# Row sums copied off PSUM by ScalarE, and the causal diagonal applied after the exponential

## What was changed

It does four things in the attention part. The sums' matmul moves behind the products with V of its group, and ScalarE copies bank 6 to SBUF at the start of the next group, so that the bank is free from then. VectorE takes the reciprocals from that copy, one group later, around and behind the adds of the group in which the multiply stood, and multiplies last. The mask matmuls go; GpSimd multiplies the 128x128 diagonal blocks of both heads (128x256 elements) by 1 or exp(-50) in the ring, and the products with V and the adds of such a tile wait for that. GpSimd's weight splits are spread one to a group.

```diff
@@ scores
-                                         start=ph == 0, stop=ph == 2 and not diag)
-                if diag:
...
-                            ins = eng.matmul(out[h][:, cols], k.mask[i][hp, :],
-                                             k.ident[hp, :], start=False, stop=i == 1)
+                                         start=ph == 0, stop=ph == 2)
@@ av, add
-                q.wait_ge(t["exp"], T + 1)
+                q.wait_ge(*ready(T))
@@ sums
-                free[6] = (t["rec"], 4 * n + 4)
+                free[6] = (t["sumsb"], n + 1)
@@ tensor_body
-                    if ended(u, g) >= 0:
-                        sums(ended(u, g))
                     if 40 * u + g:
                         av(40 * u + 2 * g - 2)
                         av(40 * u + 2 * g - 1)
+                    if ended(u, g) >= 0:
+                        sums(ended(u, g))
@@ scalar_body
+            def keep_sums(n):
+                q.wait_ge(t["ogl"], n)
+                q.wait_ge(t["sum"], n + 1)
+                eng.activation(rs, k.bank[6], AF.Copy).then_inc(t["sumsb"], 1)
...
+                    if g and ended(u, g - 1) >= 0:
+                        keep_sums(ended(u, g - 1))
@@ vector_body
             def reciprocal(n, c):
-                q.wait_ge(t["ogl"], n)
-                q.wait_ge(t["sum"], n + 1)
-                eng.reciprocal(rs[:, c * 128:(c + 1) * 128],
-                               k.bank[6][:, c * 128:(c + 1) * 128]
-                               ).then_inc(t["rec"], 1)
+                q.wait_ge(t["sumsb"], n + 1)
+                piece = rs[:, c * 128:(c + 1) * 128]
+                eng.reciprocal(piece, piece).then_inc(t["rec"], 1)
...
-                    n, m = ended(u, g), ended2(u, g)
+                    m = ended2(u, g)
                     add(40 * u + 2 * g)
-                    if n >= 0:
-                        reciprocal(n, 0)
-                        reciprocal(n, 1)
                     if m >= 0:
+                        reciprocal(m, 0)
+                        reciprocal(m, 1)
+                    add(40 * u + 2 * g + 1)
+                    if m >= 0:
+                        reciprocal(m, 2)
+                        reciprocal(m, 3)
                         multiply(m)
-                    add(40 * u + 2 * g + 1)
-                    if n >= 0:
-                        reciprocal(n, 2)
-                        reciprocal(n, 3)
@@ pool_body
+            def mask(T):
+                off = (TILES[T % 40][1] - 4 * TILES[T % 40][0]) * 128
+                block = ring[T % RING].rearrange("p (h c) -> p h c", h=2)[
+                    :, :, off:off + 128]
+                q.wait_ge(t["const"], 16)
+                q.wait_ge(t["exp"], T + 1)
+                eng.tensor_tensor(block, block,
+                                  k.mask.unsqueeze(1).broadcast_to([128, 2, 128]),
+                                  ALU.mult
+                                  ).then_inc(t["masked"], 1)
...
+                    for j in (2 * g, 2 * g + 1):
+                        if TILES[j][1] >= 4 * TILES[j][0]:
+                            mask(40 * u + j)
-                        for L in range(a, b)[0:2] if g == first else range(a, b)[2:]:
+                    for L in range(FIRST.get(u, 0), FIRST.get(u + 1, 0)):
+                        i = L - FIRST[u]
+                        if g == (12 + i if u == 0 else i // 2 if u == 7 else i):
                             split_slice(L)
```

More of the change, by code:

```diff
@@ L75, in setup @@
         k.w_in[n] = nc.dram_tensor("W" + n, shape, F32, kind="ExternalInput").ap()
-    k.aux_in = nc.dram_tensor("aux", [128, 320], F32, kind="ExternalInput").ap()
+    k.aux_in = nc.dram_tensor("aux", [128, 128], F32, kind="ExternalInput").ap()
     k.y_out = nc.dram_tensor("y", [SEQS, S, D], F32, kind="ExternalOutput").ap()
@@ L91, in sb @@
         return nc.alloc_sbuf_tensor(name, shape, dtype).ap()
-    k.mask = [sb(f"mask{i}", [128, 128], BF16) for i in range(2)]
-    k.ident = sb("ident", [128, 64], BF16)
+    k.mask = sb("mask", [128, 128], F32)
     k.ones_f = sb("ones_f", [128, 64], F32)
@@ L104, in setup @@
               "xsplit", "wcold", "wsplit", "vproj", "vevac", "qkproj", "qkhi", "qklo",
-              "score", "exp", "acc", "av", "sum", "rec", "onf", "ogh", "ogl",
+              "score", "exp", "masked", "acc", "av", "sum", "sumsb", "rec", "onf", "ogh", "ogl",
               "pacc", "pout", "pin", "puse", "pter", "ptr", "pcast",
@@ L438, in acc_no, with masked_no, ready @@
             return 36 * u + TILE0[qt] - qt + max(kc, 1)
+        def masked_no(T):
+            u, j = divmod(T, 40)
+            return 16 * u + sum(kc >= 4 * qt for qt, kc in TILES[:j + 1])
+        def ready(T):
+            qt, kc = TILES[T % 40]
+            return (t["masked"], masked_no(T)) if kc >= 4 * qt else (t["exp"], T + 1)
         def ended(u, g):
@@ L480, in load_x @@
                 s, tc = divmod(X, TC)
-                if X == 1:
-                    q.wait_ge(t["fill"], 7)
                 q.wait_ge(t["xsplit"], 2 * (X - 1))
@@ L507, in store @@
                               ).then_inc(t[f"og{n % 2}"], 16)
-            eng.dma_start(out=xs[1][:, 0:320], in_=k.aux_in).then_inc(t["const"], 16)
+            eng.dma_start(out=k.mask, in_=k.aux_in).then_inc(t["const"], 16)
             load_x(0)
@@ L603, in scores @@
                 out = [k.bank[2 * (T % 2) + h] for h in range(2)]
-                diag = kc >= 4 * qt
                 for ph, (a, b) in enumerate(((0, 0), (0, 1), (1, 0))):
@@ L642, in sums @@
                 q.wait_ge(*free[6])
-                q.wait_ge(t["fill"], 7)
+                q.wait_ge(t["fill"], 4)
                 for h in range(2):
@@ L711, in scalar_body @@
                     pump(gens[u // 8], prep_steps(u, g))
+            keep_sums(4 * NU - 1)
         def vector_body(eng):
@@ L721, in vector_body @@
             eng.memset(k.epsc, 1e-5).then_inc(t["fill"], 1)
[L722 to L725, removed]
             def split_slice(L):
@@ L767, in add @@
                     q.wait_ge(t["sum"], n - 1)
-                    q.wait_ge(t["exp"], T + 1)
+                    q.wait_ge(*ready(T - 1))
+                    q.wait_ge(*ready(T))
                     eng.tensor_tensor(a, ring[(T - 1) % RING], ring[T % RING], ALU.add
@@ L1265, in _make_aux @@
 def _make_aux():
[L1266 to L1273, removed]
+    key = np.arange(128)[:, None]
+    query = np.arange(128)[None, :]
+    return np.where(key > query, np.float32(np.exp(-50.0)), np.float32(1.0))
 def kernel(L0_attn_x, L0_attn_Wq, L0_attn_Wk, L0_attn_Wv, L0_attn_Wr,
```

## The computation

```python
q = (x @ Wq).reshape(b, s, 16, 64)      # x: (16, 2048, 1024) f32, k and v likewise
scores = (1/8) * einsum('bqhd,bkhd->bhqk', q, k)
causal = triu(ones((s, s)), k=1)
scores = scores - 50.0 * causal         # a penalty, not minus infinity
attn = softmax(scores, axis=-1)
out = einsum('bhqk,bkhd->bqhd', attn, v) @ Wr
x = layernorm(x + out)
x = layernorm(x + ffn(x))               # gated, 4096 wide, ternary weights, int8 activations
```

## The kernel as it stood

| | |
|---|---|
| median of three runs (lowest) | 4027.45 us (4027.1) |
| profiled execution, time | 4056.28 us |
| profiled execution, span of the slowest core (core 2) | 4054.8 us |
| TensorE busy in the span | 3871.8 us (95%) |
| 100 to 2300 us: TensorE / VectorE / ScalarE / GpSimd busy | 2111.71 / 1383.17 / 910.38 / 475.01 us |
| 2100 to 2300 us: TensorE / VectorE busy | 179.94 / 180.78 us |
| exponential of a 128x1024 tile, ScalarE | 1112 ns |
| add of a tile to the accumulator, VectorE | 1385 ns (x512) |
| reciprocal of 128x128, VectorE | 920 ns (x256) |
| multiply of 128x512 by the reciprocal, VectorE | 683 ns (x64) |
| subtraction of 128x512 f32 on GpSimd | 1438 ns (x64) |

### Its profile

How to read it: one execution, slowest core, us unless ns; L and a number is a source line. 1 busy time by engine, 2 the same in 40 slices (tenths; PEclk the granted TensorE clock), 3 DMA queues, 4 the chain that set the end, 5 groups by cost and what they waited for, 6 DMA issues and landing times. The chain is left out here.

```text
span 4054.8 us, 59113 instructions; the slowest of 8 cores (4017.7 to 4054.8 us)
## 1 busy us (share of the span) xinstructions
PE 3871.8 (95%) x21472; PEld 1730.2 (43%) x21504; DVE 2295.3 (57%) x3211; ACT 1361.7 (34%) x1854; POOL 479.9 (12%) x316
## 2 busy tenths in 40 slices
PE   7999999999899999999999679999999999999998
PEld 4444443444354443444443224444444444444443
DVE  5444676764845466664579735555554445544444
ACT  2344343433335532345434312222222222222221
POOL 0121223211202122222122200000000000000000
PEclk9999999999999998899999769999999999999999
DMA  8232333320623345354355452222222222222211
GB/s 194 73 97 74 77 84 74 88 53 29 154 53 108 91 94 112 75 105 126 89 100 122 109 172 56 53 57 58 58 58 58 58 58 58 55 58 58 58 37 40
DMA packets 608207, 327.18 MB, mean 81 GB/s; under 512 B 509616, under 2 KB 567472, under 8 KB 607408
## 3 DMA queue, kind: packets, MB, share of 16 engines
q1 hardware_dynamic: 607920, 323.39, 33.1%
HBM read 193.30 MB, written 46.14 MB: 59 GB/s over the span
## 5 line engine op out<-in xcount | busy, mean ns | idle before, releaser
L774 DVE TENSOR_TENSOR acc<-acc,p 128x1024 f32<-128x1024 f32 x512 | 709.4, 1385 | 324.8 <-ACT p L701 235.5
L633 PE MATMUL psum<-p,vbuf 128*64 128x512 f32 x2560 | 633.7, 617 | 0.9 <-DVE rs L786 0.9
L701 ACT ACTIVATE p<-psum,negC 128x1024 f32<-128x1024 f32 x448 | 478.9, 1112 | 224.0 <-PE psum L608 152.8
L1024 PE MATMUL psum<-wg,xqT 128*128 128x512 fp8e4 x2048 | 488.9, 382 | 22.0 <-DMA xqT<-xq 21.9
L608 PE MATMUL psum<-q,k 64*128 64x512 bf16 x3840 | 486.2, 383 | 15.2 <-DVE q L757 5.1
L1024 PE MATMUL psum<-wu,xqT 128*128 128x512 fp8e4 x2048 | 488.6, 382 | 0.0
L1037 PE MATMUL psum<-wd,hqT 128*128 128x512 fp8e4 x2048 | 449.7, 380 | 7.4 <-DMA hqT<-hq 7.4
L1190 DVE TENSOR_TENSOR h<-psum,gts 128x512 f32<-128x512 f32 x256 | 176.9, 691 | 462.9 <-ACT gts L1072 236.1
L572 PE MATMUL psum<-wv,XT 128*128 128x256 bf16 x3072 | 367.7, 280 | 49.9 <-DVE rs L780 28.3
L589 PE MATMUL psum<-XT,wq 128*128 128x512 bf16 x1536 | 352.0, 387 | 21.7 <-DVE rs L780 21.6
L1006 PE MATMUL psum<-wr,o 128*128 128x512 bf16 x1504 | 341.4, 388 | 32.0 <-DMA o<-otl_sc 22.2
(11 more groups left out here) (97 smaller groups left out, 2942.8 us busy)
## 6 DMA issues: line engine op xcount, KB each, us to landing
pw<-Wg SPq DMA_DIRECT2D x64, 512.0 KB, 3.9
pw<-Wu SPq DMA_DIRECT2D x64, 512.0 KB, 4.1
pw<-Wd SPq DMA_DIRECT2D x64, 512.0 KB, 4.2
xs<-x SPq DMA_DIRECT2D x32, 512.0 KB, 4.2
z<-x SPq DMA_DIRECT2D x32, 512.0 KB, 4.8
y<-z SPq DMA_DIRECT2D x32, 512.0 KB, 2.8
wst<-Wv SPq DMA_DIRECT2D x16, 512.0 KB, 6.9
wst<-Wk SPq DMA_DIRECT2D x16, 512.0 KB, 6.1
```

The lines of the kernel that those rows point to most:

```text
L633: ins = eng.matmul(k.bank[4 + n % 2][hp, :], vbuf[(u // 2) % 2][:, col:col + 64], ring[T % RING][:, h * 512:(h + 1) * 512], start=kc == 0, ...
L701: eng.activation(ring[T % RING], both, AF.Exp, bias=k.negC, scale=0.125).then_inc(t["exp"], 1)
L774: eng.tensor_tensor(a, a, ring[T % RING], ALU.add).then_inc(t["acc"], 1)
L1024: ins = eng.matmul(k.bank[2 * (ot % 2) + bk], xqT[i % 2][:, dh * 128:(dh + 1) * 128], w[:, (ot * DC + dh) * 512:(ot * DC + dh + 1) * 512], ...
```

## Measured

New time over old: 1.0122, so slower.

The changed kernel is slower: the ratio to the kernel before is 1.0122, with a 95% interval from 1.0087 to 1.0156. Undisturbed runs took 4069 to 4089 us against 4027 to 4030 us; in some executions of either kernel one die ran visibly slower than the other, and these are left out of every time and ratio here. The time forecast was 3978 us, the range ended at 4025.

A forecast was written before the change was run, and what follows sets the result against it. TensorE was taken to bound attention, busy 2111.71 of 2200 us. The terms 65 + 15 - 32 - 10 = 38 us off, and perhaps 12 us less clock loss, gave 3978 us, 8 in 10 between 3935 and 4025.

The forecast's parts named there:

- The row sums copied by ScalarE free bank 6: TensorE in attention: of 72 us of waits on bank 6 and before the sums, some 65 us go.
- the later multiply brings back 32 us: Third group of a unit: products with V wait for the multiply's bank, 2 us in each of 16 units, 32 us.
- The mask matmuls hold TensorE 0.06 us a tile: Diagonal tiles in attention: dropping their mask matmuls saves TensorE 0.06 us on each of 256 tiles, 15 us.
- The masks on GpSimd fit into 2.4 us of slack: Before the products with V: 256 masks of about 0.7 us have some 2.4 us of slack; slower adds cost 10 us.
- Fewer gaps give back 12 us of clock: TensorE: with fewer gaps, perhaps 12 us less clock loss, beside the 38 us off.
- The named danger: GpSimd's queue: masks stand behind its splits and port contention stretches VectorE's adds; about 4030 to 4060 us, say 4045.
- The stretching: VectorE's adds in attention: port contention with GpSimd lengthens them; one add beside GpSimd took 3.10 us instead of 1.2.

## Afterwards

### Why the prediction was wrong

The main cause of the slowdown is the masks on GpSimd. With them put back on TensorE, and all else as in the changed kernel, the kernel took 4000.1 us, 0.9888 of the kernel before; with the masks on GpSimd and the row sums as before it took 4121.7 us, 1.0188. The measured 1.0122 is the balance of the two, though they do not simply add: attention ended 29.8 us earlier with the row-sum part alone, 88 us later with the masks alone, and 43.5 us later with both. The end of attention is told throughout by the start of its last sums matmul, the median of the eight cores.

1. *The row sums copied by ScalarE free bank 6, and with the sums one pair of products later some 65 us of TensorE's waits go; the later multiply brings back 32 us.* Right. The waits on bank 6 went from 49.9 us to nothing in the traces, the one before the sums from 22.3 to 5.1 us. The new wait for the multiply measured 36.9 us, 14 times, 2.25 us in most units, for the reason given: the multiply stands behind an add and two reciprocals, and TensorE arrives after one group without projections. The forecast balance of this part was a gain of 33 us; with the masks on TensorE attention ended 29.8 us earlier than before. That it comes so near is in part luck: TensorE's idle time fell by 23 us there (118 to 95), since the wait for the multiply was 43.5 us and not 32, and the rest is clock, which the forecast counted apart.

2. *The mask matmuls hold TensorE 0.06 us a tile, 15 us in all.* Right in size: two tiles with the diagonal now take TensorE 1.40 us from the first score to the products (650.81 to 652.21 us) and took 1.52.

3. *The masks on GpSimd fit into 2.4 us of slack and cost 10 us.* This step failed. It measured, against the kernel with the masks on TensorE, 73.3 us of a longer attention (2328.7 against 2255.4 us), and that although 15 us of mask matmuls were saved: some 88 us in place of 10. I looked at the way from an exponential through the mask to the product with V, and that way does have slack in most units. I did not look at what stands behind the masks in GpSimd's queue. Before, GpSimd ran ahead and had split the next unit's K and Q weights 9 us before TensorE wanted them. A mask waits for an exponential of its own unit, so no split behind it can start earlier than that. TensorE waited 56.5 us for split weights in the changed kernel, 28.1 us for masks, and of the mask waits 23.2 us came at the end of attention (behind 2200 us), where masks stood behind result halves and casts that waited for VectorE and a DMA. With the K and Q splits of ten units moved ahead of the masks, and the same instructions otherwise, the waits for these two fell from 43.7 to 10.2 us and attention ended 31.9 us earlier. That shows the order in the queue as the cause of this part.

   The Trainium skill, page "TensorE: Matmul & The Clock Gate", section "Architectural detail: the array is 16× 32×32, not 1× 128×128", says that each core of GpSimd works strictly first in, first out. The trace agrees: on core 3 one K split started at 663.41 us, right behind the second mask of its unit, and TensorE stood idle for it for 2.56 us.

4. *Fewer gaps give back 12 us of clock.* Wrong in sign, since the gaps grew: TensorE stood idle for 164 us of attention and for 118 before. After a gap of 2.56 us in front of a K projection the granted clock fell to 0.50 (1.2 GHz) and 24 matmuls took 7.03 and not 5.35 us. By an estimate (1 less the granted clock, added up over attention) the lower clock cost 54 us in the changed kernel and 41 before. With the masks on TensorE it cost 33: there fewer gaps (95 us idle) did give clock back, by this estimate 8 us and not 12.

   The same page of the Trainium skill, in "Part 1: The HAM clock gate", says that idle time of the array brings the lower level back. The trace agrees at this gap, with 1.7 us lost, but not at every gap of its length: a wait of 2.79 us on the same core was followed by a projection of 5.34 us.

5. *It ends slower if masks queue behind splits and contention stretches the adds: 4045 us.* The named danger was near, but the other way round: mostly the splits queue behind the masks. The stretching is not the cause. VectorE's adds took 1392 ns on average after and 1385 before, 1397 with no mask on GpSimd at all, and the kernel with the moved splits was faster with adds of 1433 ns. I had also priced a mask at 0.7 us; it measured 1086 ns.

What stays open: with the K and Q splits moved, attention still ends 41 us later than with the masks on TensorE (2296.8 against 2255.4 us). The trace names 34.9 us of mask waits and 23.0 us of remaining split waits (12.8 + 7.0 + 3.2) there; no run took these away one by one. How much of the waits comes from GpSimd's own instructions being longer while VectorE works (a mask took 0.73 us on core 3 while VectorE stood idle and 1.69 beside its adds) was not separated from the order either. Nor was the change run with the masks on GpSimd and the splits not spread.

### What to carry to other kernels

Before work is given to an engine that idles, list what stands behind it in that engine's queue and when each of these is needed: an idle engine may be one that runs ahead, and an instruction that waits for fresh data takes that lead from everything behind it. Price such a move by the lead of the old work (here 9 us, lost), not only by the slack of the new. When a change has two parts, run each alone: here a gain of 1.1% was hidden under a loss.

### What the runs showed of the hardware

After one wait of 2.56 us on TensorE the granted clock fell to 0.50 for a stretch, which made the wait cost 1.7 us more; after another of 2.79 us on the same core the next 24 matmuls took 5.34 us, the full speed. On core 3 six of seven waits of 2.3 to 2.9 us for K or Q weights were followed by a slow projection (6.7 to 7.0 us), on core 0 two of seven. So the length of one wait did not decide it, and these runs do not show what did.

GpSimd's 128x256 multiply by a broadcast mask took from 715 to 1767 ns (core 3): 0.73 us at 652.99 us, while VectorE stood idle, and 1.69 us each for the two from 660.09 us, beside VectorE's adds. The mean was 1086 ns on the profile page's core.
